# B's gated sums earlier and over B itself, their turn through DRAM on SyncE's queue, and A's load ahead of the next input

### Which function is being tuned?

```python
def _L0_ffn_ref(x, gate, kernel, bias, lora_A, lora_B, lora_A_shared, lora_B_shared):
    base_out = jnp.matmul(x, kernel) + bias                       # (32, 32, 512) by 512 x 512
    b = gate.shape[0]                                             # 8 groups of 4 samples
    x_flat = x.reshape(b, -1, x.shape[-1])
    A_eff = jnp.einsum('bn,nri->bri', gate, lora_A)               # 16 experts, rank 32
    B_eff = jnp.einsum('bn,nor->bor', gate, lora_B)
    Ax = jnp.einsum('bri,bti->btr', A_eff, x_flat)
    delta_flat = jnp.einsum('bor,btr->bto', B_eff, Ax)
    Ax_s = jnp.einsum('ri,bti->btr', lora_A_shared, x_flat)
    delta_flat = delta_flat + jnp.einsum('or,btr->bto', lora_B_shared, Ax_s)
    return base_out + delta_flat.reshape(x.shape[:-1] + (kernel.shape[-1],))

# _L0_cond_ref, _L0_cond2_ref: four modulated 1-D convolutions each (same, upsample, same, downsample)
# _L0_attn_ref: attention of 32 heads of 16, causal, over the 32 rows of a sample
x = x + _L0_attn_ref(_L0_cond_ref(x, cond_512, ...), ...)
x = x + _L0_ffn_ref(_L0_cond2_ref(x, cond_512, ...), ...)
```

### Which lines change?

The step LB moves from behind PV.6 of the first chain to behind OUT.4, ahead of E1.0. Its result `bsum` lies over the first half of `lb` (whose place the first chain's kernels had before, and the output buffer `yout` has later) instead of in a place of its own. The four loads that turn the sums move from ScalarE's queue (step BT, which goes) to SyncE's, behind `second_input(3)`. The load of A (`lora_a_rows`) moves ahead of `second_input(3)`, with its wait for the last V; the shared weights move from ahead of it to behind the turned sums. The first two outputs wait until the sums have been stored.

```diff
--- before.py
+++ after.py
@@ -247,9 +247,9 @@
 
         la, at = sb_at("la", w_at, [128, 4, L])
         lb, _ = sb_at("lb", ka_at, [128, 4, L])
+        bsum, _ = sb_at("bsum", ka_at, [128, 2, L])
         aT, at = sb_at("aT", at, [128, PH, G + 1, RANK])
         axT, at = sb_at("axT", at, [128, 2, 128])
-        bsum, at = sb_at("bsum", at, [128, 2, L])
         asum, at = sb_at("asum", at, [128, 2, L])
         assert at <= w_end
         bT, at = sb_at("bT", qt_at, [128, HG, L])
@@ -311,9 +311,9 @@
         order += of(0, "TR.2 TR.3") + of(1, "R1.0 R2.1 R1.1") + of(0, "SC.0 KM.1 EX.0 V.1 AP.4 NT.0 FX.4 SC.1 QK.2 KM.2 EX.1 QE.2 PV.0 NT.1")
         order += of(0, "SC.2 KM.3 OUT.0 V.2 PV.1 EX.2 NT.2 TR.4 TR.5 OUT.1 SC.3 V.3 PV.2 EX.3 NT.3 QK.4 KM.4 QE.4 OUT.2 AP.6 FX.6")
         order += of(0, "SC.4 KM.5 PV.3 EX.4 NT.4 V.4 TR.6 TR.7 OUT.3 SC.5 V.5 PV.4 EX.5 NT.5") + of(1, "GA.0 XE.0")
-        order += of(0, "QK.6 KM.6 QE.6 OUT.4") + of(1, "E1.0") + of(0, "SC.6 KM.7") + of(1, "E2.0") + of(0, "PV.5 EX.6 V.6")
+        order += of(0, "QK.6 KM.6 QE.6 OUT.4") + of(1, "LB.0 E1.0") + of(0, "SC.6 KM.7") + of(1, "E2.0") + of(0, "PV.5 EX.6 V.6")
         order += of(1, "E3.0") + of(0, "NT.6 OUT.5 V.7") + of(1, "E4.0") + of(0, "SC.7") + of(1, "AP.0 FX.0") + of(0, "PV.6 EX.7 NT.7")
-        order += of(1, "LB.0 TR.0 TR.1") + of(0, "OUT.6") + of(1, "BT.0 AP.2 FX.2 LA.0") + of(0, "PV.7") + of(1, "LT.0 KH.0")
+        order += of(1, "TR.0 TR.1") + of(0, "OUT.6") + of(1, "AP.2 FX.2 LA.0") + of(0, "PV.7") + of(1, "LT.0 KH.0")
         order += of(0, "OUT.7") + of(1, "KL.0 XE.1 AX.0 Y.0 TR.2 TR.3 Y.1 E1.4")
         order += of(1, "AX.2 E2.4 Y.2 E3.4 AP.4 E4.4 FX.4 Y.3 TR.4 TR.5 AP.6 FX.6 AX.4 Y.4 TR.6 TR.7 Y.5 AX.6 Y.6 Y.7")
         banks_of = {"PA": 1, "PB": 1, "R3": 2, "R2": 2, "R1": 3, "E1": 1, "E2": 3, "E3": 2, "E4": 2, "AP": 2, "TR": 1,
@@ -453,13 +453,21 @@
                     sp.dma_start(lb[32 * t:32 * t + 32], of_expert[t]).then_inc(lora_in, 16)
 
             def lora_a_rows():
+                done(sp, ("V", 0, G - 1))
                 sp.dma_start(la[:, :, :].rearrange("p k l -> p (k l)"),
                              lora_a.rearrange("n (q k) l -> (n q) (k l)", k=4)).then_inc(la_in, 16)
 
+            def turn_sums():
+
+                sp.wait_ge(sums_out, 16)
+                done(sp, ("SC", 0, G - 1))
+                of_group = sums.rearrange("(n s i) a l -> i a n s l", s=HG, i=2)
+                for i in range(2):
+                    for k in range(2):
+                        sp.dma_start(bT[64 * i + 16 * k:64 * i + 16 * k + 16], of_group[i, k]).then_inc(sums_in, 16)
+
             def shared_weights():
-                done(sp, ("V", 0, G - 1))
                 sp.dma_start(aT[:, :, G, :], lora_asT).then_inc(shared_in, 16)
-                done(sp, ("SC", 0, G - 1))
                 for i in range(2):
                     sp.dma_start(bT[64 * i + 32:64 * i + 64], lora_bsT.unsqueeze(1).broadcast_to((RANK, HG, L))).then_inc(b_shared, 16)
 
@@ -508,9 +516,10 @@
             sp.dma_start(row[:, :], ffn_b.partition_broadcast(128)).then_inc(bf_in, 16)
             keep(4)
             keep(5)
+            lora_a_rows()
+            second_input(3)
+            turn_sums()
             shared_weights()
-            second_input(3)
-            lora_a_rows()
             second_input(4)
             keep(6)
             second_input(5)
@@ -860,15 +869,6 @@
                     last = af(z[:, t].rearrange("p g n -> p (g n)"), a[:, 256 * (t % 2):256 * (t % 2) + 256], ACT.Identity,
                               bias=bqk[:, bias + t:bias + t + 1])
                 last.then_inc(ready, 1)
-
-            def turn_sums():
-
-                act.wait_ge(sums_out, 16)
-                done(act, ("SC", 0, G - 1))
-                of_group = sums.rearrange("(n s i) a l -> i a n s l", s=HG, i=2)
-                for i in range(2):
-                    for k in range(2):
-                        nc.scalar.dma_start(bT[64 * i + 16 * k:64 * i + 16 * k + 16], of_group[i, k]).then_inc(sums_in, 16)
 
             nc.scalar.dma_start(cwa[0][:, :], chain_w[0][:, 0:N_A]).then_inc(cwa_in[0], 16)
             squares(0)
@@ -945,8 +945,6 @@
                 elif kind == "LA":
                     for i in range(2):
                         af(asum[:, i, :], filled(act, step, i), ACT.Copy).then_inc(a_sums, 1)
-                elif kind == "BT":
-                    turn_sums()
                 elif kind == "EX":
                     act.wait_ge(shifted, g + 1)
                     af(S[:, g % 2, :], S[:, g % 2, :], ACT.Exp).then_inc(exp_done, 1)
@@ -1307,6 +1305,8 @@
                 dve.wait_ge(xf_ready, g + 1)
                 if g >= 2:
                     dve.wait_ge(y_out[g % 2], 16 * (g // 2))
+                else:
+                    dve.wait_ge(sums_out, 16)
                 tt(yout[:, g % 2, :], a, xres[:, g, :], ALU.add).then_inc(y_ready, 1)
 
             for step in order:
```

### What did one profiled run look like?

How to read it: one execution, slowest core, us unless ns; L and a number is a source line. 1 busy time by engine, 2 the same in 40 slices (tenths; PEclk the granted TensorE clock), 3 DMA queues, 4 the chain that set the end, 5 groups by cost and what they waited for, 6 DMA issues and landing times.

```text
span 291.8 us, 5843 instructions
## 1 busy us (share of the span) xinstructions
PE 268.2 (92%) x2328; PEld 167.3 (57%) x2328; DVE 190.3 (65%) x346; ACT 111.7 (38%) x276; POOL 82.7 (28%) x95
## 2 busy tenths in 40 slices
PE   2399989999899999999999999899969889999995
PEld 2335269834348957589284896764413466653753
DVE  0868899627579798989477987899780404523211
ACT  4004620671093886039093283901703402013400
POOL 0860064700192343006063062900000009600000
PEclk9999999999999999999999999999986979799999
DMA  7999999989106000042185170023999941044001
GB/s 266 198 225 389 374 203 211 355 180 243 39 1 146 0 2 35 5 135 47 38 193 99 38 144 4 0 74 99 261 323 222 213 87 71 20 99 102 36 36 72
DMA packets 22491, 38.57 MB, mean 132 GB/s; under 512 B 7489, under 2 KB 7489, under 8 KB 22081
## 3 DMA queue, kind: packets, MB, share of 16 engines
q1 hardware_dynamic: 21712, 35.52, 48.1%
q10 hardware_dynamic: 752, 2.69, 3.1%
HBM read 33.48 MB, written 4.72 MB: 131 GB/s over the span
## 4 chain that ended last, share of the span: by engine, by line
PE 67%; DVE 12%; DMA 8%; ACT 6%; issue 4%; POOL 1%; SPq 1%; POOLq 0%; DVEq 0%; ACTq 0%
PE acc L702 24%; PE acc L653 9%; PE acc L759 6%; PE acc L731 4%; DMA xim<-scratch 4%; PE acc L551 3%; ACT km L854 3%; PE acc L659 3%; PE acc L572 3%; DVE pblk L1278 2%; PE acc L785 2%; DMA scratch<-xres 2%; DMA chs<-in_chain_s 2%; PE acc L671 1%; PE acc L560 1%
## 5 line engine op out<-in xcount | busy, mean ns | idle before, releaser
L1036 POOL TENSOR_TENSOR km<-kT,const 128x1024 f32<-128x1024 f32 x16 | 33.1, 2067 | 52.3 <-ACT kT L860 27.8
L1278 DVE STREAM_TRANSPOSE pblk<-S 32x512 f32<-32x512 f32 x64 | 45.0, 703 | 1.2
L854 ACT ACTIVATE km<-kT,const 128x128 f32<-128x128 f32 x128 | 38.4, 396 | 15.9 <-PE acc L731 15.9
L702 PE MATMUL acc<-cH,wH 128*128 128x256 f32 x128 | 36.6, 286 | 0.5 <-DVE cL L1241 0.5
L702 PE MATMUL acc<-cH,wL 128*128 128x256 f32 x128 | 36.2, 283 | 0.0
L702 PE MATMUL acc<-cL,wH 128*128 128x256 f32 x128 | 36.2, 283 | 0.0
L759 PE MATMUL acc<-woT,oT 128*128 128x512 f32 x64 | 29.2, 599 | 0.7 <-ACT oT L935 0.7
L892 ACT ACTIVATE o_t<-acc,beta,d4c 128x512 f32<-128x512 f32 x16 | 11.6, 774 | 45.0 <-PE acc L659 30.2
L702 PEld LDWEIGHTS acc<-cH,wH 128*128 128x128 f32 x128 | 24.5, 192 | 1.4 <-DVE cL L1241 1.0
L702 PEld LDWEIGHTS acc<-cL,wH 128*128 128x128 f32 x128 | 24.6, 192 | 0.0
L702 PEld LDWEIGHTS acc<-cH,wL 128*128 128x128 f32 x128 | 24.5, 192 | 0.0
(11 more groups left out here) (179 smaller groups left out, 516.0 us busy)
## 6 DMA issues: line engine op xcount, KB each, us to landing
xim<-in_x SPq DMA_DIRECT2D x32, 256.0 KB, 8.7
xim<-scratch SPq DMA_DIRECT2D x32, 256.0 KB, 6.9
wqkvT<-in_w_qkvT SPq DMA_DIRECT2D x4, 768.0 KB, 14.9
xres<-in_x SPq DMA_DIRECT2D x8, 256.0 KB, 12.4
scratch<-xres SPq DMA_DIRECT2D x8, 256.0 KB, 3.2
out<-yout SPq DMA_DIRECT2D x8, 256.0 KB, 2.0
cwb<-in_chain_w SPq DMA_DIRECT2D x2, 800.0 KB, 14.5
woT<-in_w_outT SPq DMA_DIRECT2D x1, 1024.0 KB, 12.9
```

The lines of the kernel that those rows point to most:

```text
L702: product = mm(out_, stationary[x_][:, s], moved, start=n_ == 0, stop=last and n_ == 3 * PH - 1, skip_group_check=not last)
L854: last = af(km[:, t, h, :], kT[:, t, place(g), :], ACT.Copy, scale=const[:, C_MASK + h:C_MASK + h + 1])
L1036: tt(km[:, t], kT[:, t, place(g), :].unsqueeze(1).broadcast_to((128, 8, 128)), mask, ALU.mult).then_inc(km_ready[t], 1)
L1278: last = v.transpose(pblk[q, half_, :, 32 * b:32 * b + 32], S[q, g % 2, 512 * half_:512 * half_ + 512].rearrange("p (h k) -> p h k", k=C))
```

### What were the times without the change?

| what | before |
|---|---|
| time, median of 2 runs | 291.74 us (291.70 to 291.77) |
| the profiled execution's own time | 293.66 us |
| its span in the trace | 291.8 us |
| TensorE (PE) busy | 268.2 us, 92% |
| VectorE (DVE) busy | 190.3 us, 65% |
| ScalarE (ACT) busy | 111.7 us, 38% |
| GpSimd (POOL) busy | 82.7 us, 28% |
| DMA moved | 38.57 MB, mean 132 GB/s |
| chain of waits, by engine | PE 67%, DVE 12%, DMA 8%, ACT 6%, issue 4% |
| mean granted TensorE clock | 0.977 |

### Did it help?

Run time went up by 2.2%.

The changed kernel is slower: 298.75 us (median of 11 executions, 296.4 to 301.5) against 292.08 us (10 executions) of the kernel before beside it, a ratio of 1.0215 with a 95% interval of 1.0172 to 1.0257. The profiled execution took 296.0 us with a span of 294.2 us (before: 293.66 and 291.8 us), both at a mean granted clock of 0.977; DMA moved the same 38.57 MB; TensorE was busy for 266.1 us, 90%. The ratios leave out the executions that took over 1.5% more than the fastest of the same kernel, and the medians hold all of them. So the change makes the kernel slower; whether by more than 2% the first interval leaves open.

The account below looks back on a forecast made before the run. It took TensorE, held by one input load amid full DMA engines, as the bound: 2 + 1.6 + about 1.9 = 5.5 us gained, less 1 us for the second chain; 291.7 - 4.5 = 287.2 us, range 283.8 to 290.8.

Parts of the forecast that it names:

- The load of the fourth input of the second chain: Input load TensorE pauses 2.79 us for; forecast to land at about 214 instead of 216.1, taking 2 us off the pause.
- A's sums: Eight products of the gated sums behind the pause; back at full clock instead of 3.58 us, a gain of 1.6 us.
- 5.5 us ahead: TensorE's total gain at 230: 2 us of pause, 1.6 us on A's sums, about 1.9 us on the tile's rest.
- the rest of the tile: Products after A's sums, the second half stretched in the same way; about 1.9 us was to come back.
- moves with TensorE: Last residual's store, its edges and GpSimd's bias add follow TensorE's lead unless full DMA queues hold them; 1 us taken off.
- neither added nor saved: B's 1.94 us of TensorE work is moved ahead, with its amount unchanged.
- The way to the other side: Pause stays 3 us or more, clock falls as before, B's turned sums delay the residual's store: 292.5 us.
- The late issue of 1.9 us: The tile's load can be issued only when an earlier tile is done, now 1.9 us later.

### Why was the prediction wrong?

The forecast was 287.2 us, 4.5 us faster, with a range of 283.8 to 290.8. Measured were 298.75 us, 6.7 us slower than the kernel before (4.9 us in a second measurement, 298.03 against 293.14 us). A slowdown of over 2% had been given 5%; the ratios were 1.0215 (1.0172 to 1.0257) and 1.0177 (1.0131 to 1.0222).

**What held.** The load of the fourth input of the second chain was forecast to land at 214 instead of 216.1 and to end most of TensorE's 2.8 us pause: it landed at 214.6, and the pause was 0.4 us. A's sums were to take 1.9 us instead of 3.6: 1.94. Together with the rest, TensorE was to be 5.5 us ahead when the feed-forward starts: it was 4.75 us ahead (229.5 against 234.3). The products behind the pause began 1.5 us sooner where 2 us were forecast, and the rest of the tile gave back 1.6 us where 1.9 us were.

**The step that failed** is the next one: that the second chain (store of the last residual, the small loads of its edges from DRAM, GpSimd's work, VectorE's first output) "moves with TensorE", less 1 us for the DMA queues. It did not move forward at all; the edges were requested 1.9 us later than before (239.8 against 237.9). Set against TensorE's lead of 4.75 us, the chain fell back by 6.65 us, where 1 us had been taken off. From the request for the sixth residual's store to the request for the edges, every kernel with all of its loads and the last store in its old place took 37.1 to 38.6 us, whether its TensorE paused at 213 or not. What fixes this length is open: with 384 KB less to load it was 36.8 us. DMA share was 1.04 from 205 to 235 in the kernel before and 1.06 in the changed one. What TensorE won inside that stretch it could not spend: it stood 4.6 us for the edges instead of 2.8 us for the input. The profile before had shown both: full queues from 203 to 236 us (DMA share 1.03), and a chain of waits that went by DMA, the last store's 5.86 us, behind TensorE's part.

**The main cause of the slowdown is that the change starts this stretch late and moves TensorE's idle time to its end, in front of the edges, where nothing is left to hide it.** It has two parts of about equal size.

- B's sums early cost 1.07% alone (0.57 to 1.56%). The prediction counted their 1.94 us as moved, "neither added nor saved". That is a second step that failed. Before, they stood at 205.05, behind the request for the input that TensorE then waited for; now they stand at 179.91, ahead of the scores of the seventh tile (182.33 instead of 180.17), and from there VectorE's work leads to the sixth residual: its store was asked for 22.5 us behind VectorE's addition of the fifth attention output, which nothing in the change touches, in all six profiles with the whole of B's sums early, and 20.4 us in all three with them late. From that request to the request for the edges it takes about as long as before (37.3 and 37.6 us), so these 2.1 us go through to the edges (1.9 us) and to the restart, the first product that TensorE does behind its waits for them (2.0 us).
- A ahead of the input cost 0.80% alone (0.45 to 1.16%). It made nothing in the stretch longer (37.1 us); it took the pause at 213 away and gave 4.4 us of waiting at 244 to 248 instead of 0.6. In the profile the cost lies behind these waits: from the restart to the end 46.4 us instead of 44.8 us, for the same 304 products, at a granted clock of 0.90 instead of 0.96. The kernels in whose profiles TensorE waited more than 2 us there needed 45.2 to 46.4 us from the restart on, the two where it waited under 1 us 44.8 and 43.3 us. But the loss does not grow with the wait: 4.4 us of waiting were followed by 46.4 us, and 6.0 us in the changed kernel by 45.2 us. That the waits bring the lower clock is read from these profiles; no run set the clock apart from the wait.

**What shows that the loss goes through the last store.** With the last store and the edges merely asked for ahead of the seventh tile's reload, the changed kernel took 292.8 us instead of 298.0 to 298.8 us; the same exchange in the kernel before gave nothing clear of noise (1.0031, 0.9973 to 1.0089). The reason is in the changed kernel's trace: the residual exists at 227.2, SyncE asks for its store at 231.7, since it stands in the program behind a reload, the seventh tile's, whose data (the seventh residual's store, 9.9 us in flight) isn't in DRAM yet.

**The way to the other side that I named** was another one: the pause staying at 3 us and the turned sums holding the store back. Neither was what happened. The pause went, and with the turned sums back on ScalarE's queue the kernel took 297.1 us, the edges requested at 240.35. The late issue of 1.9 us was in that sentence, but it was weighed only against the next input, not against the whole stretch.

The profile pair shows 2.3 us of the difference (296.0 against 293.66), the medians 6.7. A second profile of the changed kernel (298.5 us) is nearer to its medians. Its span is 4.9 us longer than that of the kernel before: 2.1 us from the late request for the sixth residual's store, 1.0 us between that request and the edges, 1.6 us behind the restart at a granted clock of 0.93 instead of 0.96, and 0.3 us before the change acts. In the first profile the same four parts are 2.1, -0.3, 0.4 and 0.1 us. So the late start is there each time, and the other parts vary between executions.

Over whole executions the clock differs too. The two profiles of the pair have the same mean clock, 0.977. But in the 39 executions of the kernel before beside the experiments that the ratios use its median was 0.987 (0.975 to 0.994), and the changed kernel never came above 0.977 in 18 executions, with medians of 0.974 and 0.971. Executions of before at 0.993 or more took 289.8 to 291.9 us, those at 0.975 to 0.977 292.9 to 293.9 us. By an estimate from these executions the lower clock goes with some 2 us of the difference of the medians; it is no third cause beside the two parts, whose ratios hold it already. The rest of the gap between profiles and medians is open.

### What carries over to other kernels?

When the DMA engines are full for 30 us and the next stage needs a store of that stretch, ask when the stretch starts and where the store stands in the queue, before the pauses of the main engine inside it. Here, taking a pause of 2.8 us away with A's load ahead brought the edges only 0.4 us nearer to the start of the stretch, and TensorE waited at its end instead. Work that is "only moved" has to be followed from its new place through every engine behind it to the first request of such a stretch. And an engine that asks for its transfers in program order should ask for the small store with a reader close behind it ahead of the large load that nobody needs for another 30 us, above all when that load must itself wait for something. Here this was worth 5.2 to 6.0 us in the changed kernel.

### What did the runs show of the hardware?

- Slow products can follow TensorE's waits. The twelve products of one output took 2.96 us at the full granted clock (2.4 GHz) and, in the second profile of the changed kernel, 5.42 us behind 5.5 and 1.4 us of waiting, with the granted clock at 0.50, its lower level (1.2 GHz); their starts are 0.43 us apart there instead of 0.23. The Trainium skill, "TensorE: Matmul & The Clock Gate", section "What's actually happening", says that the gate takes its ratio from how busy TensorE has been of late and knows two levels only; the two spacings agree. How many products are slowed cannot be read off the length of the wait: the same twelve took 4.39 us behind 4.6 and 1.4 us of waiting in the first profile of the changed kernel, and 4.54 us behind 0.6 us in the kernel before.
- One program varies with its granted clock. The 39 executions of the kernel before took 289.8 to 295.7 us at mean granted clocks of 0.994 to 0.975; the order is not strict, as the slowest of them had 0.983. A pair of profiles with the same clock can hide more than half of a difference of medians, as it did here (2.3 of 6.7 us).
- A residual's store of 256 KB landed 2.1 us after its issue with idle DMA engines (issued at 165 us). Issued at 218 to 220 us, among the reloads, it took 8.2 us in the kernel before and 9.9 and 11.1 us in the two profiles of the changed kernel.
